# GNN kernel on one core: some rows of the two plain sum rounds are picked by TensorE, and three orders in the attention layers are changed

## The chip, the cores and the metric

The kernel runs on 1 core of one Trainium2 chip. The metric is the device time of one execution in microseconds, as the median of the runs. Engines are called as in the profile: PE is TensorE (PEld its weight loads), DVE is VectorE, ACT is ScalarE, POOL is GpSimd, SP is SyncE, which here only issues DMAs.

## What is computed

A graph of 3125 nodes with 64 features and 50000 edges (`src`, `dst`, sorted by `dst`) goes through four blocks. Each adds its result to `x` and normalizes the rows.

```
x = _layernorm(x + _L0_gnn_ref(...))   # three attention layers, each a softmax over a node's edges
x = _layernorm(x + _L1_gnn_ref(...))   # two layers with one 64x64 matrix for each of 65 edge types
x = _layernorm(x + _L2_gnn_ref(...))   # neigh = segment_sum(x[src], dst); (1 + eps) * x + neigh
x = _layernorm(x + _L3_gnn_ref(...))   # agg = segment_sum(x[src] * edge_weight, dst); two dense layers
```

The last two blocks each need one sum, over the edges of a node, of the rows `x[src]`, the second of them weighted. These are the two plain sum rounds of the change.

## The kernel before, in words

**Chunks, steps, halves.** The sorted edges are cut into 391 chunks of 128 (one edge on each partition), the nodes into 25 tiles of 128. A chunk that holds edges of two tiles is used twice, so there are 391 + 25 = 416 steps. Eight steps are a half (52 halves), 16 steps are an iteration of the attention layers (26 iterations). Eight chunks are a load (49 loads, the last of 7 chunks).

**A plain sum round** (`gin`, then `wgin`). SP stores `x` as a table in HBM (L531). POOL fetches each chunk's 128 rows by one indirect DMA (L573) into `rows`, a ring of 64 chunks in 8 parts (`gather_chunks`). ACT puts the indices of the next load into `idx_now` (L702, `stage_all`), for load j once half j - 5 is summed. DVE marks for each step which of a tile's 128 nodes each edge goes to: a 128x128 float32 one-hot, times the edge's weight in `wgin` (`one_hots`, L1161 and L1163, in `sum_round`), up to two halves ahead of PE. PE multiplies the one-hots with the fetched rows and adds into the tile's place in PSUM (`add` in `add_gathered`, L936); half j waits for the landing of load j. Four halves are left after the last load (L946), then DVE reads the sums (`read_sums`, L1218).

**The two rounds of the typed layers** (`rels`) use the same `gather_chunks` and `add_gathered` with another table. Ahead of each, PE makes that table (L982).

**An attention layer** (`gats`). PE and DVE project the nodes (`project`, L767, L1181). DVE then splits the nodes' logits into bf16 parts (`in_parts`, L1206 and L1211) and only then signals `table_ready` (L1236): SP stores the table (L502) and, behind it on the same queue, loads rows of node numbers (L486); PE clears its sums. POOL fetches 16 chunks for an iteration into a ring of 4 (L557). For an iteration i, ACT copies the fetched logits once landed (`take_logits`, L670), PE turns them (`turn_logits`, L853), DVE scans for maxima (L1255, L1257), PE looks up the nodes' logits (`look`, L861) and turns the maxima (L867), DVE forms the weights and the messages (up to `weighed`, L1285), and PE adds them one iteration later in two halves (`add`, L879 and L881). ACT keeps the sums at the chunks' ends (`ends_kept`, L647), which the next `add` waits for. Only in the first layer PE also waits for `table_ready` before it turns the keys (L824) that ACT copies and DVE compares in `segments` (L1087, L1089), and SP stores the first layer's table only after `segments`.

**Order.** Each engine runs its own list; the order on an engine is the order of the code, and engines wait for each other by counts of semaphores.

## Time and profile before

| | us |
|---|---|
| median of 3 runs | 4549.47 (4549.17 to 4550.09) |
| the profiled execution | 4550.93 |
| its span in the trace | 4549.1 |

| engine | busy us | share of the span | instructions |
|---|---|---|---|
| PE | 2428.0 | 53% | 12999 |
| PEld | 2099.6 | 46% | 13026 |
| DVE | 1723.0 | 38% | 4087 |
| ACT | 331.1 | 7% | 949 |
| POOL | 2719.1 | 60% | 2839 |

A row of a timeline gives the start in us, the duration, the engine, the line, the operation and its operands (out<-in by name, partitions x elements and type), how many equal instructions are merged, and in brackets the idle time of the engine just before and what ended it. "issue" is idle time for which the profile shows no wait. TensorE's granted clock is given as a share of 2.4 GHz, so 0.50 is its lower level of 1.2 GHz. The span of a POOL instruction is the writing of its descriptors, not the transfer.

### The profile page before, as it was taken

The numbers are of one execution on the slowest core, as the hardware profiler recorded it, in microseconds if no ns is written. First come the engines' busy times: TensorE is split into PE (matmuls) and PEld (weight loads), VectorE is DVE, ScalarE is ACT, GpSimd is POOL, SyncE is SP. The second block draws the span as 40 slices with busy tenths as digits, with TensorE's granted clock in tenths as the row PEclk, the third lists the DMA queues.
The fourth block names the chain that finished last, engine by engine and source line by source line (L and its number), as shares of the span: only waits on it lengthen the run. The fifth ranks groups of instructions, "written<-read, shape, count | busy, mean of one in ns | idle before, by whom it ended". The sixth has DMA issues, their size and how long they took to land.

```text
span 4549.1 us, 50659 instructions
## 1 busy us (share of the span) xinstructions
PE 2428.0 (53%) x12999; PEld 2099.6 (46%) x13026; DVE 1723.0 (38%) x4087; ACT 331.1 (7%) x949; POOL 2719.1 (60%) x2839
## 2 busy tenths in 40 slices
PE   5587665467663676649644449533343333433334
PEld 3477664466662666634444444333333333333333
DVE  5554334244333333355545565322231111322225
ACT  0000000000000000014100004100000000000000
POOL 0567770777743777730477750477757777577770
PEclk7555555555555555559655559655555555555555
DMA  1122220322212222308622218411111111111110
GB/s 30 38 62 57 57 48 21 65 55 57 55 26 52 56 57 55 70 15 340 186 51 51 51 31 330 144 26 26 26 18 32 26 26 26 25 26 26 26 26 8
DMA packets 192065, 273.33 MB, mean 60 GB/s; under 512 B 106161, under 2 KB 107721, under 8 KB 179493
## 3 DMA queue, kind: packets, MB, share of 16 engines
q0 software_dynamic: 90368, 97.84, 12.9%
q1 hardware_dynamic: 101625, 174.55, 11.5%
q8 instruction: 43, 0.70, 0.1%
q14 instruction: 29, 0.24, 0.0%
HBM read 161.45 MB, written 110.73 MB: 60 GB/s over the span
## 4 chain that ended last, share of the span: by engine, by line
POOL 54%; issue 20%; PE 15%; DVE 8%; DMA 2%; ACT 0%; POOLq 0%; SPq 0%; DVEq 0%; ACTq 0%
POOL ring L573 32%; POOL ring L557 22%; PE ps L982 6%; PE ps L936 2%; PE ps L838 1%; PE ps L767 1%; PE ps L879 1%; PE ps L757 1%; DVE onehot L1169 0%; PE ps L861 0%; DMA gat_nodes<-ends_table 0%; DVE arena L1282 0%; PE ps L881 0%; DVE arena L1285 0%; PE ps L802 0%
## 5 line engine op out<-in xcount | busy, mean ns | idle before, releaser
L557 POOL DMA_INDIRECT ring<-gat_table,idx_now x1248 | 1195.6, 958 | 641.9 <-issue 378.4
L936 PE MATMUL ps<-ring,onehot 128*128 x3328 | 761.2, 424 | 1236.1 <-DMA ring<-x_table,idx_now 660.5
L936 PEld LDWEIGHTS ps<-ring,onehot 128*128 128x128 f32 x3328 | 724.8, 330 | 1275.1 <-issue 1275.1
L573 POOL DMA_INDIRECT ring<-rel_table,idx_now x782 | 749.3, 958 | 603.2 <-ACT idx_now L702 365.5
L573 POOL DMA_INDIRECT ring<-x_table,idx_now x782 | 741.3, 948 | 321.4 <-issue 237.7
L879 PE MATMUL ps<-arena 128*128 128x80 f32 x2496 | 857.4, 447 | 60.5 <-issue 59.0
L879 PEld LDWEIGHTS ps<-arena 128*128 128x128 f32 x2496 | 681.1, 333 | 69.3 <-issue 69.3
L881 PEld LDWEIGHTS ps<-pick_ends,arena 128*88 128x88 f32 x2496 | 516.2, 267 | 0.0
L881 PE MATMUL ps<-pick_ends,arena 128*88 (+1 forms) x2496 | 467.0, 258 | 0.0
L1163 DVE TENSOR_SCALAR onehot<-iota,node_of,count 128x128 f32<-128x128 f32 x832 | 223.1, 370 | 402.6 <-PE ps L936 394.6
L982 PE MATMUL ps<-arena,x3T 128*128 128x512 bf16 (+1 forms) x1324 | 279.6, 368 | 3.0 <-ACT x3s L716 1.7
L1261 DVE TENSOR_REDUCE arena<-ps 128x128 f32<-128x384 f32 x156 | 87.0, 558 | 497.8 <-PE ps L861 497.8
L1163 DVE TENSOR_SCALAR onehot<-iota,node_of,weight 128x128 f32<-128x128 f32 x416 | 111.5, 367 | 395.4 <-PE ps L936 395.2
L853 PE MATMUL ps<-ident,arena 128*128 128x128 f32 x78 | 37.0, 474 | 415.5 <-ACT arena L670 415.5
L1161 DVE TENSOR_SCALAR onehot<-iota,node_of 128x128 f32<-128x128 f32 x416 | 87.7, 297 | 419.5 <-PE ps L936 419.3
L853 PEld LDWEIGHTS ps<-ident,arena 128*128 128x128 f32 x78 | 14.2, 182 | 427.2 <-ACT arena L670 371.5
L1255 DVE TENSOR_TENSOR_SCAN arena<-by_segment,ps 128x128 f32<-128x128 f32 (+1 forms) x78 | 32.8, 420 | 422.6 <-PE ps L853 422.6
L982 PEld LDWEIGHTS ps<-arena,x3T 128*128 128x128 bf16 x1350 | 128.8, 99 | 135.1 <-issue 6.0
L1154 DVE TENSOR_SCALAR onehot_T<-arena,part 128x1024 bf16<-128x1024 bf16 x208 | 106.0, 510 | 209.3 <-PE ps L925 173.8
L1417 DVE COPY arena<-ps 128x512 f32<-128x512 f32 x200 | 138.3, 692 | 114.7 <-PE ps L982 114.4
L1282 DVE TENSOR_TENSOR arena<-ps,node_sum 128x2048 f32<-128x2048 f32 x78 | 178.1, 2283 | 0.0
L861 PE MATMUL ps<-nodeq,onehot_T 128*128 x1248 | 121.4, 216 | 45.1 <-issue 42.4
(266 smaller groups left out, 1958.0 us busy)
## 6 DMA issues: line engine op xcount, KB each, us to landing
arena<-node_rows SPq DMA_DIRECT2D x208, 256.0 KB, 3.3
rel_table<-arena SPq DMA_DIRECT2D x48, 1056.0 KB, 4.0
rel_table<-arena SPq DMA_DIRECT2D x48, 1024.0 KB, 3.9
ring<-gat_table,idx_now POOLq DMA_INDIRECT x1248, 2.5
ring<-rel_table,idx_now POOLq DMA_INDIRECT x782, 2.5
ring<-x_table,idx_now POOLq DMA_INDIRECT x782, 2.4
arena<-in_L_gnn_W SPq DMA_DIRECT2D x4, 1040.0 KB, 8.6
gat_nodes<-ends_table SPq DMA_DIRECT2D x3, 1000.0 KB, 5.6
```

Of the source, the lines that this page charges most:

```text
L557: pool.indirect_dma_start(out=ring[:, b, k, :], out_offset=None, in_=gat_table, in_offset=bass.IndirectOffsetOnAxis(ap=idx_now[:, 2 * b + ...
L573: pool.indirect_dma_start(out=rows[:, b * HALF + k, :], out_offset=None, in_=table, in_offset=bass.IndirectOffsetOnAxis(ap=idx_now[:, b, k ...
L861: ins = pe.matmul(looked_ps[:, k, :], onehot_T[:, q, k, :], nodeq[:, 0, bass.ds(to[k], 3 * LOOK)], start=True, stop=True, skip_group_check ...
L879: pe.matmul(flat[:, bass.ds(to[k], D + 2 * HEADS)], edge_hot[:, a, s, :], msg[:, a, s, HEADS:], start=False, stop=False, skip_group_check= ...
L881: ins = pe.matmul(ends_ps[:, 4 * s:4 * s + 4], msg[:, a, s, :], pick_ends[:, bass.ds(i * RUN + s, 1), :].squeeze(1), start=True, stop=True ...
L936: ins = pe.matmul(flat[:, bass.ds(to[k], D)], onehot[:, q, k, :], rows_flat[:, bass.ds(row[k], D)], start=False, stop=False, skip_group_ch ...
L982: ins = pe.matmul(ps[:, bank_of(slot, n), 0:m], x3T[:, slot, turned, :], w_part[k][:, n * 512:n * 512 + m], start=k == 0, stop=k == 2)
L1154: v.tensor_scalar(onehot_T[:, q].rearrange("p k e -> p (k e)"), node_rows_in[:, slot, :], part[:, 0:1], None, ALU.is_equal).then_inc(r.tur ...
L1161: ins = v.tensor_scalar(onehot[:, q, k, :], iota[:], c(node_of), None, ALU.is_equal)
L1163: ins = v.tensor_scalar(onehot[:, q, k, :], iota[:], c(node_of), c(scale), ALU.is_equal, ALU.mult)
L1282: v.tensor_tensor(edge_hot[:, a], iota_ps.unsqueeze(1).broadcast_to([P, RUN, P]), node_sum[:, bass.ds(i * RUN, RUN)].unsqueeze(2).broadcas ...
L1417: v.tensor_copy(stage[:, slot, n * 512:(n + 1) * 512], ps[:, bank_of(slot, n), :]).then_inc(ex_.out_v.sem, 1)
```

## The change

In the two plain sum rounds, from load 4 to load 47, POOL fetches 7 chunks of a load instead of 8. The eighth chunks of four loads (a group; 11 groups in a round) are made on chip. A code in bf16 of each source number is written to HBM once in the setup; SP loads the codes of a group's 512 edges to all partitions; DVE compares them with the codes of the nodes of each of the 25 tiles (128x512 bf16); PE multiplies each such one-hot with the tile's rows of `x`, split into three bf16 parts (25 x 4 matmuls of 192 columns), and DVE adds the three parts into the ring's slots (`combine`). PE does the matmuls of the next group behind the first three `add`s of a group, DVE the compares of the group after that behind its one-hots.

In the attention layers three things move: `table_ready` is signalled right behind the projection, ahead of `in_parts`; ACT does `ends_kept(i - 1)` ahead of `take_logits(i + 1)`; and in the last iteration PE does both `add`s of the iteration before ahead of `turn_logits`.

```diff
+QUAD = 4
+GROUPS_T = (LOADS - 1) // QUAD
+CODE = 115 * P
+UNITS = (0, 9, 17, 25, 25)
...
+        tile_code = sb("tile_code", [P, TILES], I32)
+        tile_hot = arena[:, 0:2 * TILES * QUAD * P // 2].bitcast(BF16).rearrange("p (a t e) -> p a t e", a=2, t=TILES)
+        codes = arena[:, TILES * QUAD * P:TILES * QUAD * P + 2 * QUAD * P // 2].bitcast(BF16).rearrange("p (a e) -> p a e", a=2)
...
+        made_ps = [ps[:, 5 + q // 2, q % 2 * 3 * D:(q % 2 + 1) * 3 * D] for q in range(QUAD)]
...
+            def load_codes(r, g):
+                if g >= 3:
+                    r.tile_hot.wait(sp, TILES * (g - 2))
+                else:
+                    rels[1][1].finished.wait(sp, 1)
+                    r.tile_hot.wait(sp, 0)
+                sp.dma_start(codes[:, g % 2, :],
+                             code_rows.rearrange("(j k) e -> k j e", k=HALF)[HALF - 1:HALF, g * QUAD:(g + 1) * QUAD, :].broadcast_to([P, QUAD, P]))\
+                  .then_inc(r.codes_in[g % 2].sem, 16)
...
+            sp.wait_ge(codes_ready, 1)
+            sp.dma_start(code_rows.rearrange("(b p) e -> p b e", p=P),
+                         code_out[:, 0:EB * P // 2].bitcast(BF16).rearrange("p (b e) -> p b e", b=EB)).then_inc(codes_stored, 16)
...
             for r in (gin, wgin):
+                for g in range(1, 3):
+                    load_codes(r, g)
                 r.table_ready.wait(sp, 1)
                 sp.dma_start(x_table.rearrange("(t p) f -> p t f", p=P), x[:]).then_inc(r.table[0].sem, 16)
+                for g in range(3, GROUPS_T):
+                    load_codes(r, g)
...
                 def load(j, b, n):
+                    if r.mixed and not (isinstance(j, int) and (j < QUAD or j == LOADS - 1)):
+                        n = HALF - 1
                     r.staged.wait(pool, j + 1)
...
-                with pool.Fori(0, LOADS // PARTS) as i:
+                for b in range(PARTS):
+                    load(b, b, HALF)
+                with pool.Fori(1, LOADS // PARTS) as i:
                     for b in range(PARTS):
                         load(i * PARTS + b, b, HALF)
                 load(LOADS - 1, 0, SHORT)
...
                     if not (isinstance(i, int) and i >= ITERS - DEEP):
                         r.weighed.wait(act, i + 1)
                         stage_run(r, i + DEEP, b)
+                    if not first:
+                        ends_kept(i - 1)
                     if not (isinstance(i, int) and i == ITERS - 1):
                         take_logits(i + 1, (b + 1) % DEEP, j + (b + 1) // DEEP)
-                    if not first:
-                        ends_kept(i - 1)
...
                     first = isinstance(i, int) and i == 0
+                    if last:
+                        add(i - 1, (b - 1) % 2, 0)
+                        look(i * 2, 0)
+                        add(i - 1, (b - 1) % 2, 1)
+                        turn_logits(i, b, j)
+                        look(i * 2 + 1, 1)
+                        turn_maxima(i)
+                        return
                     turn_logits(i, b, j)
                     look(i * 2, 0)
...
+            def add_mixed(r, add):
+                def units(g, a, q):
+                    for t in range(UNITS[q], UNITS[q + 1]):
+                        r.tile_hot.wait(pe, g * TILES + (t + 1 - TILES))
+                        if t == 0:
+                            r.made.wait(pe, g - 1)
+                        for k in range(QUAD):
+                            ins = pe.matmul(made_ps[k], tile_hot[:, a, t, k * P:(k + 1) * P], x3[:, t, :],
+                                            start=t == 0 and k % 2 == 0, stop=t == TILES - 1, skip_group_check=True)
+                        if t == TILES - 1:
+                            ins.then_inc(r.units_done.sem, 1)
+                def eight(i, last):
+                    for b in range(PARTS):
+                        if b % QUAD == 0 and not (isinstance(i, int) and i == 0 and b == 0):
+                            r.made.wait(pe, i * 2 + b // QUAD)
+                        add(i * PARTS + b, b % 2, b, i * (16 * (HALF - 1)) + 16 * r.pool_rows(b, 1))
+                        if not (last and b >= QUAD):
+                            units(i * 2 + (b // QUAD + 1), (b // QUAD + 1) % 2, b % QUAD)
+                r.parts_ready.wait(pe, 1)
+                eight(0, False)
+                with pe.Fori(1, LOADS // PARTS - 1) as i:
+                    eight(i, False)
+                eight(LOADS // PARTS - 1, True)
+                for half in range(LOADS - 1, HV):
+                    add(half, half % 2, 0, 16 * r.pool_rows(0, LOADS // PARTS) + 16 * SHORT if half == LOADS - 1 else None)
...
+            if_code = lambda o, i: v.tensor_scalar(o, i, float(CODE), 65536.0, ALU.add, ALU.mult)
...
+            then(if_code(code_now.bitcast(I32), lists[:, 1].rearrange("p b e -> p (b e)")))
+            done(v.tensor_scalar(node_sum[:, 0:TILES], iota[:, 0:TILES], float(P), part[:, 0:1], ALU.mult, ALU.add))
+            then(v.tensor_copy(code_out[:, 0:EB * P // 2].bitcast(BF16), code_now))
+            v.sem_inc(codes_ready, 1)
+            then(if_code(tile_code[:], node_sum[:, 0:TILES]))
...
+            v.wait_ge(codes_stored, 16)
...
                 project(pj, D + 2 * HEADS, ((ht, 0, None), (sm[0], D + HEADS, None)))
+                v.sem_inc(r.table_ready.sem, 1)
...
                 in_parts(w1[:, :, 0:LOOK], tuple((0, m * LOOK) for m in range(3)))
-                v.sem_inc(r.table_ready.sem, 1)
...
+            def mixed_round(r, scale):
+                xin, mid, high, low = x[:], x3[:, :, 0:D], x3[:, :, D:2 * D], x3[:, :, 2 * D:]
+                def compare(g, a, q, loaded):
+                    if q == 0:
+                        r.codes_in[a].wait(v, loaded * 16)
+                        if not (isinstance(g, int) and g <= 2):
+                            r.units_done.wait(v, g - 2)
+                    for t in range(UNITS[q], UNITS[q + 1]):
+                        v.tensor_scalar(tile_hot[:, a, t, :], codes[:, a, :], tile_code[:, t:t + 1].bitcast(F32), None, ALU.is_equal)\
+                         .then_inc(r.tile_hot.sem, 1)
+                def mark(half, q):
+                    if not (isinstance(half, int) and half < 2):
+                        r.summed.wait(v, half - 1)
+                    one_hots(half * HALF, q, scale).then_inc(r.hot.sem, 1)
+                def combine(g, parity):
+                    r.units_done.wait(v, g)
+                    to = rows.rearrange("p (b k) c -> p b k c", k=HALF)
+                    for h in range(2):
+                        at = parity * QUAD + 2 * h
+                        ins = v.tensor_reduce(to[:, at:at + 2, HALF - 1, :],
+                                              ps[:, 5 + h, 0:2 * 3 * D].rearrange("p (k m c) -> p k c m", k=2, m=3), X, ALU.add)
+                    ins.then_inc(r.made.sem, 1)
+                def eight(i, last):
+                    for b in range(PARTS):
+                        mark(i * PARTS + b, b % 2)
+                        n, q = b // QUAD, b % QUAD
+                        if not last and q < 3:
+                            g = i * 2 + (n + 2)
+                            compare(g, n % 2, q, i + (n + 1))
+                        if q == 3 and not (last and n == 1):
+                            combine(i * 2 + (n + 1), (n + 1) % 2)
+                then(v.tensor_copy(high, xin))
+                then(v.tensor_tensor(w1, xin, high, ALU.subtract))
+                then(v.tensor_copy(mid, w1))
+                then(v.tensor_tensor(low, w1, mid, ALU.subtract))
+                v.sem_inc(r.parts_ready.sem, 1)
+                for q in range(3):
+                    compare(1, 1, q, 1)
+                eight(0, False)
+                with v.Fori(1, LOADS // PARTS - 1) as i:
+                    eight(i, False)
+                eight(LOADS // PARTS - 1, True)
+                for half in range(LOADS - 1, HV):
+                    mark(half, half % 2)
+                read_sums(r, u, D)
...
-            sum_round(gin, None)
+            mixed_round(gin, None)
...
-            sum_round(wgin, weight)
+            mixed_round(wgin, weight)
```

## Rows read from the trace of the kernel before

**Rows 1.** The page, part 4: the chain that ended last, by line

```profile
POOL ring L573 32%; POOL ring L557 22%; PE ps L982 6%; PE ps L936 2%; PE ps L838 1%; PE ps L767 1%; PE ps L879 1%; PE ps L757 1%; DVE onehot L1169 0%; PE ps L861 0%; DMA gat_nodes<-ends_table 0%; DVE arena L1282 0%; PE ps L881 0%; DVE arena L1285 0%; PE ps L802 0%
```

**Rows 2.** Busy time by window: the second attention layer and the first plain sum round

```profile
core 0: us, PE busy (x) PEld busy (x) DVE busy (x) ACT busy (x) POOL busy (x), PEclk, DMA share, GB/s
770.00:1370.00 600.00, 386.07 (x2219) 357.24 (x2219) 221.36 (x426) 38.26 (x137) 397.34 (x416) 0.50 0.25 50
3419.00:3925.00 506.00, 189.51 (x831) 180.73 (x831) 84.46 (x400) 8.97 (x47) 371.16 (x391) 0.50 0.14 25
```

**Rows 3.** The page, part 5: busy, mean ns | idle before, its releaser

```profile
L557 POOL DMA_INDIRECT ring<-gat_table,idx_now x1248 | 1195.6, 958 | 641.9 <-issue 378.4
...
L573 POOL DMA_INDIRECT ring<-x_table,idx_now x782 | 741.3, 948 | 321.4 <-issue 237.7
...
L1161 DVE TENSOR_SCALAR onehot<-iota,node_of 128x128 f32<-128x128 f32 x416 | 87.7, 297 | 419.5 <-PE ps L936 419.3
...
L1261 DVE TENSOR_REDUCE arena<-ps 128x128 f32<-128x384 f32 x156 | 87.0, 558 | 497.8 <-PE ps L861 497.8
```

**Rows 4.** Timeline of the first plain sum round: its start, middle and end

```profile
3413.57 3.22 DVE L1161 TENSOR_SCALAR onehot<-iota,node_of 128x128 f32<-128x128 f32 x16 [0.16 <-DVE x L1199]
...
3431.00 3.67 PE L936 MATMUL ps<-ring,onehot 128*128 x16 [29.33 <-DMA ring<-x_table,idx_now]
...
3600.09 0.94 POOL L573 DMA_INDIRECT ring<-x_table,idx_now  x1 [0.30 <-issue]
...
3601.41 3.67 PE L936 MATMUL ps<-ring,onehot 128*128 x16 [6.34 <-DMA ring<-x_table,idx_now]
...
3911.67 13.91 PE L936 MATMUL ps<-ring,onehot 128*128 x64 [5.33 <-DMA ring<-x_table,idx_now]
```

**Rows 5.** Timeline where the first typed layer begins: splitting x, first bf16 matmuls

```profile
2045.27 1.82 DVE L1406 CAST gat_nodes<-x 128x1600 bf16<-128x1600 f32 x1
...
2054.59 0.15 PEld L982 LDWEIGHTS ps<-arena,x3T 128*128 128x128 bf16 x1 [0.28 <-issue]
2055.02 0.15 PEld L982 LDWEIGHTS ps<-arena,x3T 128*128 128x128 bf16 x1 [0.28 <-issue]
```

**Rows 6.** Timeline inside the second attention layer

```profile
1090.86 0.48 DVE L1154 TENSOR_SCALAR onehot_T<-arena,part 128x1024 bf16<-128x1024 bf16 x1
...
1090.97 1.17 POOL L557 DMA_INDIRECT ring<-gat_table,idx_now  x1 [0.30 <-issue]
...
1101.26 0.30 ACT L670 COPY arena<-ring 128x128 f32<-128x128 f32 x1 [4.39 <-DMA ring<-gat_table,idx_now]
...
1102.66 1.04 PE L861 MATMUL ps<-nodeq,onehot_T 128*128 x8 [0.58 <-issue]
```

**Rows 7.** Timeline at the start of the second attention layer

```profile
786.37 0.37 DVE L1229 TENSOR_TENSOR small<-gat_nodes,small 128x200 f32<-128x200 f32 x1
...
791.71 0.37 SPq L502 DMA_DIRECT2D gat_table<-gat_nodes  x1
...
798.35 0.98 POOL L557 DMA_INDIRECT ring<-gat_table,idx_now  x1 [52.34 <-DMA gat_table<-gat_nodes]
```

**Rows 8.** Timeline of the first attention layer, where the keys are turned

```profile
94.62 5.58 PE L824 MATMUL ps<-ident,arena 128*128 128x128 f32 x26 [5.77 <-DVEq L1236]
...
100.65 3.60 DVE L1089 TENSOR_TENSOR arena<-arena 128x3302 f32<-128x3302 f32 x1 [6.13 <-ACT arena L640]
```

**Rows 9.** Timeline of PE and ACT at the end of the first attention layer

```profile
694.23 0.48 PE L853 MATMUL ps<-ident,arena 128*128 128x128 f32 x1 [6.40 <-ACT arena L670]
...
709.51 0.71 PE L879 MATMUL ps<-arena 128*128 128x80 f32 x2 [0.48 <-ACT work L647]
...
721.23 0.21 ACT L647 COPY work<-ps 88x64 f32<-88x64 f32 x1 [11.95 <-PE ps L881]
```

**Rows 10.** Timeline of DVE in the setup, before the new code

```profile
22.06 8.13 DVE L1038 TENSOR_SCALAR arena<-arena 128x512 bf16<-128x512 f32 x24
30.68 0.68 DVE L1040 TENSOR_REDUCE ends<-ps 24x1 f32<-24x512 f32 x1 [0.48 <-PE ps L793]
```

More of the change, by code:

```diff
@@ L177, in build @@
         idx_now = sb("idx_now", [P, PARTS, HALF], I32)
+        tile_code = sb("tile_code", [P, TILES], I32)
+        tile_hot = arena[:, 0:2 * TILES * QUAD * P // 2].bitcast(BF16).rearrange("p (a t e) -> p a t e", a=2, t=TILES)
+        codes = arena[:, TILES * QUAD * P:TILES * QUAD * P + 2 * QUAD * P // 2].bitcast(BF16).rearrange("p (a e) -> p a e", a=2)
+        code_now, code_out = (arena[:, n * EB * P:(n + 1) * EB * P] for n in (3, 0))
         nodeq = sb("nodeq", [P, 3, BANKS * 512], BF16)
@@ L250, in build @@
         node_rows = dram("node_rows", [STEPS, P], BF16)
+        code_rows = dram("code_rows", [EB * P, P], BF16)
         ends_table = dram("ends_table", [TILES * P + STEPS, D + 2 * HEADS])
@@ L305, in __init__ @@
                     self.staged = signal("listed", LOADS * m)
-                    self.gathered = [signal(f"gathered{b}", 16 * HALF * (LOADS // PARTS) * m + (16 * SHORT * m if b == 0 else 0))
-                                     for b in range(PARTS)]
+                    self.mixed = kind in ("sum", "weighted")
+                    turns = LOADS // PARTS
+                    landed = [16 * HALF * turns * min(m, 2) + 16 * self.pool_rows(b, turns) * max(m - 2, 0)
+                              + (16 * SHORT * m if b == 0 else 0) for b in range(PARTS)]
+                    self.gathered = [signal(f"gathered{b}", landed[b]) for b in range(PARTS)]
+                    if self.mixed:
+                        self.codes_in = [signal(f"codes_in{a}", 16 * ((GROUPS_T - 1 - a) // 2 + a) * (m - 2)) for a in range(2)]
+                        self.tile_hot = signal("tile_hot", TILES * (GROUPS_T - 1) * (m - 2))
+                        self.units_done = signal("units_done", (GROUPS_T - 1) * (m - 2))
+                        self.made = signal("made", (GROUPS_T - 1) * (m - 2))
+                        self.parts_ready = signal("parts_ready", m - 2)
                 if kind == "gat":
@@ L340, in __init__, with pool_rows @@
                     self.ends_back = signal("ends_back", 16 * m)
+            @staticmethod
+            def pool_rows(b, turns):
+                return (HALF - 1) * turns + (1 if b < QUAD else 0)
         class Projection:
@@ L378, in build @@
         ones_ready = sem("ones_ready")
+        codes_ready, codes_stored = sem("codes_ready"), sem("codes_stored")
         picks_ready, picked, edge_lists_ready = sem("picks_ready"), sem("picked"), sem("edge_lists_ready")
@@ L938, in add @@
                     ins.then_inc(r.summed.sem, 1)
+                if r.mixed:
+                    add_mixed(r, add)
+                    return
                 if counting:
```

## The prediction

> **What bounds the kernel now.** I read the chain that ended last first: by line, POOL's row gathers carry it, 32% of the span in the sum rounds of both kinds and 22% in the attention layers [rows 1]. The window view then shows that no engine is full in a plain sum round: in 506 us POOL is busy for 371, PE for 190, DVE for 84, and the granted clock is 0.50, the lower level [rows 2]. The rest of POOL's time is "issue": 741.3 us busy and 237.7 us of issue for 782 gathers, so one gather costs 1.252 us [rows 3], and 391 of them are 489 us of a round. The timeline agrees: each gather comes 0.30 us behind the last, while PE waits 6.34 us for the landing ahead of each half and needs 3.67 us for it [rows 4]. So a plain sum round lasts as long as POOL has gathers to issue, plus a tail. An attention layer is alike: 416 gathers at about the same pace [rows 2].
>
> **Fewer gathers.** A load falls from 8 gathers to 7 for loads 4 to 47: 44 a round, 88 in both. 88 x 1.252 = **-110.2 us**, if POOL stays the bound. A group of four loads then lasts 28 x 1.252 = 35.1 us instead of 40.1. What is late next is the question; PE, DVE, the queues and the new waits must each fit in 35.1 us.
>
> **PE.** A group adds 100 bf16 matmuls of 192 columns to four halves of 3.67 us, 14.7 us [rows 4]. The trace has none of that shape. The nearest row is the typed layer's bf16 matmul of 512 columns: two weight loads lie 0.43 us apart, which is 512 columns at 1.2 GHz, and each weight load, 0.15 us, is hidden beneath the matmul ahead of it [rows 5]. So 192 columns cost 0.16 us, a group 16 us, and PE 30.7 of 35.1 us. Lower end: the same at the clock's upper level, 0.08 us, since PE will be busier than the 0.50 rows; this changes nothing while POOL is the bound. Upper end: the weight load not hidden, 0.16 + 0.15 = 0.31 us. Eight matmuls of the attention lookup, with addresses from registers, took 1.04 us, 0.13 each [rows 6], so issuing fits too. I take 0.16, because the row is alike in type and in having a new weight load for each matmul. PE then falls behind by about 1 us in the first three halves of a group and catches up in the fourth, which has no such matmuls. Cost on the path: 0. Without the cover, PE binds from (35.1 - 14.7) / 100 = 0.204 us a matmul on.
>
> **DVE.** For a group: four halves of one-hots as before (87.7 us for 52 halves, 1.69 us each [rows 3]), 25 compares, and two reductions of 0.56 us by the row of the same size [rows 3]. The nearest compare is the setup's, 128x512 from float32 to bf16: 24 in 8.13 us, 0.34 each [rows 10]; the new one reads bf16, and 0.48 us for twice the width [rows 6] makes 0.24. 6.8 + 25 x 0.24 to 0.34 + 1.1 = 14 to 16.4 us of 35.1. Cost: 0.
>
> **The waits.** DVE's `combine` waits for the group's last matmul; queued behind it are the next half's one-hots, for which PE waits. PE has the `add` of the fourth half meanwhile (3.67 us), against 1.1 + 1.7 us. PE's wait for `made` stands ahead of the next half's `add`, which waits for its gathers anyway. SP gets 22 loads of codes and one store in the setup; in the sum rounds its queue holds nothing else but the two table stores, and each load has a group's time to land, with 0.14 of the DMA engines used [rows 2]. At a round's start DVE has four ops of 1.82 us to split x [rows 5], 25 compares and a half of one-hots: 7.3 + 6 to 8.5 + 1.7 = 15 to 17.5 us, against 17.4 us from the end of the norm to the first landing [rows 4]. Cost: 0. The tail (5.33 us for the landing, 13.91 us for four halves [rows 4]) stays.
>
> **What the compares do to POOL.** In the attention layer a gather that normally takes 0.94 us took 1.17 beside a DVE compare in bf16 of 0.48 us [rows 6]. The bounds: an attention iteration has 16 gathers, at a mean of 958 ns against 0.94 undisturbed [rows 3, 4], so its two such ops cost 0.29 us together, at most 0.14 each. In the sum rounds the mean is 948 ns; eight gathers lose 0.06 us to a burst of eight float32 one-hots, 0.008 each. The new compare lies between: bursts of 8 or 9 on end like the second, twice its bytes, half of the first's. I take 0.016, by the nearer row (the burst on the same engine beside the same gathers). 25 x 11 x 2 = 550 compares: **+8.8 us**, with ends 0 and 550 x 0.14 = 77.
>
> A rule speaks against this change. The Trainium skill, page "SBUF — State Buffer", section "Who interferes with whom", says that a VectorE op in a two-port mode holds the port pair that GpSimd also needs for the whole instruction, and GpSimd fully blocks. The 1.17 us gather agrees; the almost undisturbed gathers beside bursts of one-hots do not look like a block for the length of a burst.
>
> **The attention layers.** `table_ready` moves ahead of 5.3 us of DVE work (786.37 to 791.71), and POOL's first gather comes 6.6 us behind SP's store [rows 7]. In the second and third layer the table store, the loads of node numbers behind it on SP and PE's clearing all move up by 5.3 us; DVE's split is over before the first landing. POOL then issues without a break, so the layer ends 5.3 us sooner. In the first layer the store waits for `segments`, but PE's key transposes wait for the signal (5.77 us idle), and DVE idles 6.13 us for their copies [rows 8], more than the 5.3. Three layers: **-15.9 us**; lower end 0 for the first layer, -10.6.
>
> ACT's copy of the ends moves ahead of `take_logits`: ACT idled 4.39 us there for the gather [rows 6], and the copy takes 0.21 [rows 9]. Cost 0. In the last iteration PE idles 6.40 us until the last landing; now it does both halves of an `add` there. But they last 11.7 us (709.51 to 721.23), so the logits are turned at 687.8 + 11.7 = 699.5 instead of 694.23; of the 15.3 us that followed up to 709.51, half an add, 5.9 us, falls out of the way. 699.5 + 15.3 - 5.9 = 708.9 against 709.51 [rows 9]. I take **0**; ends -1.5 and +1.5 for three layers.
>
> **The setup.** Five small DVE ops come in where DVE idled 0.48 us for PE [rows 10]. At 0.34 us for a 512-wide one, about 1.4 us in all: **+0.9 us**. The wait for the codes' store stands some 30 us later.
>
> **The sum.** -110.2 + 8.8 - 15.9 + 0 + 0.9 = -116.4 us. The profiled execution took 4550.93 us (span 4549.1), so 4434.5; the median before stands 1.5 us under it: **4433 us**.
>
> **Rivals.**
>
> - *PE becomes the bound.* For it: 30.7 of 35.1 us is little slack, and PE also waits for a count every four matmuls. Against it: the hidden weight loads [rows 5]. Halfway to not hidden, at 0.22 us, a group takes 36.7 us: 22 x 1.6 = 35 us back, **4468 us**. At 0.31 it would exceed what the gathers cost before.
> - *The compares lock POOL out: slower.* If POOL stands still for the length of each burst, a group loses its 25 compares, 6 to 8.5 us [rows 6, 10], less the part of a gather that needs no port: by the gather that lost 0.23 us to an op of 0.48 [rows 6] some 0.25 us a burst. So about 6.5 us against the 5.0 saved: 22 x 1.5 = 33 us more, less the 15 of the other parts, **4567 us**. It decides against the change from 0.23 us a compare on (5.0 us and 0.7 for the attention part, over 25). Against it: the 0.008 us of the bursts in these very rounds, and 0.14 at most elsewhere [rows 3]. This is the case that the rule of the Trainium skill, page "SBUF — State Buffer", would give.
> - *The gathers removed buy nothing.* If something else paced POOL, say the staging by ACT, only the attention part stays: **4535 us**. Against it: 0.30 us between gathers, also across loads, with "issue" as the only cause [rows 3, 4].
>
> **How the numbers follow.** Forecast 72%; PE bound or a middling price of the compares 14%; locked out, or PE above 0.25 us, 8%; nothing bought 4%, half of it within 0.2%; other small changes 2%, half of them slower. The forecast's own range is 4418 (no price for the compares, a few us more at the ends of layers) to 4455 (about 0.05 us a compare). To leave out no more than 2 in 10 it reaches over the PE case: **4418 to 4490**. A measurement of this kernel can tell about 0.2%, 9 us, from no change: faster 0.88, same 0.03, slower 0.09.
>
> **What would show it.** Right: gathers in the plain rounds 694 instead of 782 with a mean near 955 ns; each round about 51 us shorter; POOL still 0.30 us behind itself; PE's matmuls of 192 columns near 0.16 us, or 0.08 with a higher granted clock; PE still idle for landings. The second and third layer's first gather 5.3 us sooner. Wrong: POOL idle for ACT's staging (PE late), gathers of 1.1 us and more beside the compares, PE waiting for DVE at the group's start, or a round that is no shorter.

## The result, and the profile after

The changed kernel took a median of **4464.85 us** (4452.8 to 4471.7, 4 runs) against 4549.32 us (4547.62 to 4550.09, 4 runs) on the same chip: ratio 0.9818, 95% interval 0.9807 to 0.983. It is 84 us faster; the forecast was 116. Its runs spread over 19 us, those of before over 2.5 (over 5 to 9 in the longer series below). The profiled execution took 4468.04 us (span 4466.2), which is 33.5 us above the 4434.5 of the sum.

The page's chain by line and its groups (part 4 and part 5, columns as in [rows 1] and [rows 3]):

```profile
POOL ring L620 32%; POOL ring L602 24%; PE ps L1070 6%; PE ps L887 1%; PE ps L816 1%; PE ps L993 1%; PE ps L928 1%; PE ps L806 1%; DVE onehot L1265 0%; DMA gat_nodes<-ends_table 0%; DVE arena L1378 0%; PE ps L851 0%; PE ps L960 0%; PE ps L930 0%; DMA gat_table<-gat_nodes 0%
...
L620 POOL DMA_INDIRECT ring<-x_table,idx_now x694 | 703.5, 1014 | 292.8 <-issue 210.6
...
L1019 PE MATMUL ps<-gat_nodes,arena 128*128 128x192 bf16 x2200 | 275.5, 305 | 0.0
```

POOL's gathers still carry the end (L620 was L573, L602 was L557). There are 694 in place of 782, and each still waits 0.30 us of "issue". But the mean of one is 1014 ns, where [rows 3] has 948. So a gather costs (703.5 + 210.6) / 694 = 1.317 us, and the two rounds' gathers lasted 914.1 us instead of 979.0: 64.9 us less, not 110.2.

The two plain sum rounds, from their first to their last gather (windows as in [rows 2]):

```profile
3403.00:3849.00 446.00, 266.15 (x1868) 252.52 (x1868) 177.55 (x699) 8.87 (x46) 339.97 (x347) 0.70 0.16 29
3887.00:4355.00 468.00, 278.75 (x1868) 263.89 (x1868) 196.93 (x699) 8.68 (x45) 362.18 (x347) 0.67 0.15 27
```

Both have 347 gathers, and PE is 60% busy in both, DVE 40 to 42%: neither is a bound. Yet they take 446 and 468 us, where 391 gathers took 489 and the sum gave 489 - 51 = 438.

The mean hides what happens. Of 694 gathers 667 last 0.94 us to under 1.1; 27 last 1.7 to 3.33. The timeline of the second round shows two of them (start, duration, engine; gathers and DVE's instructions only):

```profile
3898.15 0.94 POOL L620 DMA_INDIRECT ring<-x_table,idx_now  x1 [0.30 <-issue]
3899.40 3.33 POOL L620 DMA_INDIRECT ring<-x_table,idx_now  x1 [0.30 <-issue]
3899.47 2.44 DVE L1499 TENSOR_SCALAR arena<-arena,tile_code 128x512 bf16<-128x512 bf16 x9
...
3903.03 1.05 POOL L620 DMA_INDIRECT ring<-x_table,idx_now  x1 [0.30 <-issue]
3903.88 2.35 DVE L1499 TENSOR_SCALAR arena<-arena,tile_code 128x512 bf16<-128x512 bf16 x8
3904.39 0.95 POOL L620 DMA_INDIRECT ring<-x_table,idx_now  x1 [0.30 <-issue]
3905.64 0.94 POOL L620 DMA_INDIRECT ring<-x_table,idx_now  x1 [0.30 <-issue]
...
3908.15 3.06 POOL L620 DMA_INDIRECT ring<-x_table,idx_now  x1 [0.30 <-issue]
3908.21 2.18 DVE L1499 TENSOR_SCALAR arena<-arena,tile_code 128x512 bf16<-128x512 bf16 x8
```

A burst of nine compares runs from 3899.47 to 3901.91, and the gather that began 0.07 us ahead of it ends 0.82 us behind it: nearly all of its 0.94 us of work came after the burst. The same holds at 3908. Between them, at 3903.88, the other outcome: the gather was on its way, the burst ran beside it and the next, and the gathers took 1.05, 0.95 and 0.94 us. After the 25 compares at each round's start, which every gather that began beside them passed in 0.94 or 0.95 us, there are 60 bursts of eight or nine: 25 caught a gather, which then ended 0.1 to 0.2 us or 0.8 to 0.9 us behind the burst; 35 let all gathers pass. So a held gather stands at one of two points of its course, with some 0.82 us of it left or some 0.12: one that began 0.02 us into its burst (at 3564.44, 2.27 us long) ended 0.12 behind it. A caught burst runs at 0.272 us a compare (8 in 2.18), while one that lets gathers pass takes longer (9 in 2.8 us is common). The caught gathers began between 0.6 us before and 0.5 us after the start of their burst, as did some that passed.

Above the 0.945 us of an undisturbed gather, the gathers of the first round lost 11.9 us, those of the second 34.3, if the second gather of each round is left out: 46 us against the 8.8 of the sum.

The second gather of each round is held by something else. In the first round:

```profile
3403.58 0.94 POOL L620 DMA_INDIRECT ring<-x_table,idx_now  x1 [44.11 <-ACT idx_now L751]
3403.89 1.82 DVE L1529 TENSOR_TENSOR gat_nodes<-work,gat_nodes 128x1600 bf16<-128x1600 f32 x1
3404.83 1.71 POOL L620 DMA_INDIRECT ring<-x_table,idx_now  x1 [0.30 <-issue]
```

The last operation of the split of `x`, with two sources, lets the gather pass that was on its way and holds the one that begins beside it, until 0.82 us behind its own end. It is so in both rounds of every variant of the changed kernel, at 0.81 or 0.82 us, and costs 0.8 us a round here.

The attention part is as forecast in kind. First gathers of the three layers, after; before they came at 127.48, 798.35 [rows 7] and 1428.52:

```profile
123.31 1.09 POOL L602 DMA_INDIRECT ring<-gat_table,idx_now  x1 [118.51 <-DMA gat_table<-gat_nodes]
...
789.36 0.98 POOL L602 DMA_INDIRECT ring<-gat_table,idx_now  x1 [47.24 <-DMA gat_table<-gat_nodes]
...
1413.58 0.98 POOL L602 DMA_INDIRECT ring<-gat_table,idx_now  x1 [47.00 <-DMA gat_table<-gat_nodes]
```

They are 4.2, 9.0 and 14.9 us sooner, so each layer gives 4 to 6 us, and at the end of the third the kernel is 14.7 us ahead.

### The profile page after: what moved, and what is told of

It reads as the page before. It is cut to its first block, busy times and chain, and to the rows that moved or that the text cites. A ratio compares the mean times of both kernels' runs of the same rounds, so it can differ in the third digit from the quotient of the medians.

```text
span 4466.2 us, 55560 instructions
## 1 busy us (share of the span) xinstructions
PE 2621.6 (59%) x15225; PEld 2281.3 (51%) x15226; DVE 1916.1 (43%) x4693; ACT 332.3 (7%) x949; POOL 2680.5 (60%) x2751
## 3 DMA queue, kind: packets, MB, share of 16 engines
q1 hardware_dynamic: 113769, 177.57, 11.9%
## 4 chain that ended last, share of the span: by engine, by line
POOL 56%; issue 20%; PE 14%; DVE 7%; DMA 2%; POOLq 0%; ACT 0%; SPq 0%; DVEq 0%; ACTq 0%
POOL ring L620 32%; POOL ring L602 24%; PE ps L1070 6%; PE ps L887 1%; PE ps L816 1%; PE ps L993 1%; PE ps L928 1%; PE ps L806 1%; DVE onehot L1265 0%; DMA gat_nodes<-ends_table 0%; DVE arena L1378 0%; PE ps L851 0%; PE ps L960 0%; PE ps L930 0%; DMA gat_table<-gat_nodes 0%
## 5 line engine op out<-in xcount | busy, mean ns | idle before, releaser
L602 POOL DMA_INDIRECT ring<-gat_table,idx_now x1248 | 1195.9, 958 | 627.5 <-issue 379.1
L993 PE MATMUL ps<-ring,onehot 128*128 x3328 | 691.4, 395 | 975.2 <-DMA ring<-rel_table,idx_now 508.8
L993 PEld LDWEIGHTS ps<-ring,onehot 128*128 128x128 f32 x3328 | 656.9, 302 | 1015.7 <-issue 1015.7
L620 POOL DMA_INDIRECT ring<-rel_table,idx_now x782 | 748.2, 957 | 603.7 <-ACT idx_now L751 366.1
L620 POOL DMA_INDIRECT ring<-x_table,idx_now x694 | 703.5, 1014 | 292.8 <-issue 210.6
L1019 PE MATMUL ps<-gat_nodes,arena 128*128 128x192 bf16 x2200 | 275.5, 305 | 0.0
L1019 PEld LDWEIGHTS ps<-gat_nodes,arena 128*128 128x128 bf16 x2200 | 262.8, 128 | 9.4
```

What stands on the lines that cost most here:

```text
L602: pool.indirect_dma_start(out=ring[:, b, k, :], out_offset=None, in_=gat_table, in_offset=bass.IndirectOffsetOnAxis(ap=idx_now[:, 2 * b + ...
L620: pool.indirect_dma_start(out=rows[:, b * HALF + k, :], out_offset=None, in_=table, in_offset=bass.IndirectOffsetOnAxis(ap=idx_now[:, b, k ...
L993: ins = pe.matmul(flat[:, bass.ds(to[k], D)], onehot[:, q, k, :], rows_flat[:, bass.ds(row[k], D)], start=False, stop=False, skip_group_ch ...
L1019: ins = pe.matmul(made_ps[k], tile_hot[:, a, t, k * P:(k + 1) * P], x3[:, t, :], start=t == 0 and k % 2 == 0, stop=t == TILES - 1, skip_gr ...
```

## The experiments

**Theory 1:** a burst of back-to-back compares on DVE that comes at the wrong moment holds a gather for its whole length, and this is the missing time. **Rivals:** (2) the loads of codes or PE's reads slow the gathers; (3) each compare delays a gather by its own time, burst or not; (4) PE's or DVE's work and waits bind. Each kernel is compared with the kernel before on its own chip: 4546.67 us for a1 to a4, 4547.41 for the changed kernel again, c1, c2 and a5, 4549.92 for d1 to d4. "Long" counts gathers of the profiled execution over 1.5 us, without the second of each round, which takes 1.7 us or more in every variant of the changed kernel, a1 included.

| kernel | median us | spread us | ratio to before, 95% interval | mean gather us | long |
|---|---|---|---|---|---|
| changed, again | 4460.91 | 17 | 0.9805 (0.9791 to 0.9818) | 1.017 | 24 |
| a1 no compares | 4421.31 | 9 | 0.9724 (0.971 to 0.9737) | 0.950 | 0 |
| a2 one source in PSUM | 4421.71 | 9 | 0.973 (0.9717 to 0.9743) | 0.953 | 0 |
| a3 a break at each compare | 4421.94 | 11 | 0.9727 (0.9714 to 0.9741) | 0.959 | 0 |
| c1 break of the same kind | 4449.48 | 15 | 0.9778 (0.9764 to 0.9791) | 0.993 | 0 |
| c2 one break a burst | 4438.34 | 11 | 0.9759 (0.9746 to 0.9772) | 0.977 | 20 |
| d1 float32, 128 columns | 4433.61 | 14 | 0.9742 (0.9728 to 0.9755) | 0.964 | 4 |
| d2 float32, 256 columns | 4477.79 | 17 | 0.9842 (0.9828 to 0.9856) | 1.037 | 34 |
| d3 bf16, 128 columns | 4425.49 | 13 | 0.9728 (0.9715 to 0.9742) | 0.965 | 5 |
| d4 in turn with one-hots | 4436.94 | 9 | 0.9754 (0.9741 to 0.9767) | 0.972 | 6 |
| a4 attention edits alone | 4528.87 | 7 | 0.9963 (0.9949 to 0.9976) | 0.947 | |
| a5 orders alone | 4547.06 | 8 | 1.0 (0.999 to 1.0009) | | |

**a1: the compares left out.**

```diff
-v.tensor_scalar(tile_hot[:, a, t, :], codes[:, a, :], tile_code[:, t:t + 1].bitcast(F32), None, ALU.is_equal)\
- .then_inc(r.tile_hot.sem, 1)
+if isinstance(g, int) and g == 1:
...
+else:
+    for t in range(UNITS[q], UNITS[q + 1]):
+        v.tensor_reduce(small[:, 4, 100 + a * TILES + t:101 + a * TILES + t], small[:, 3, 100:101], X, ALU.add)\
+         .then_inc(r.tile_hot.sem, 1)
```

> Leaves out the comparing: of the changed kernel's 550 compares only the 25 of the first group are made (twice over, to fill both buffers); each other one is a one-element VectorE reduction that signals in its place. So the rows that TensorE picks are those of the first group all along; GpSimd's 694 gathers, the 22 loads of codes, TensorE's 2200 unit matmuls and all waits stay. Theory 1 (the compares, which lock GpSimd out while it writes descriptors, cost the some 46 us that the changed kernel lacks against the 4434 of its sum): 4415 to 4425 us, gathers of the two sum rounds with a mean of 0.94 to 0.96 us and none over 1.5. Rival 2 (the loads of the codes, or TensorE's reads of SBUF, slow the gathers): 4455 to 4470, the long gathers stay. Rival 4 (TensorE's or VectorE's own work and waits bind): 4450 to 4470, with gathers near 0.95 us and gaps between them.

4421.31 us, mean 0.950, none long: some 40 us faster than the changed kernel (34 to 43 by the ratios, since they ran on different chips), with all the codes' loads, PE's matmuls and the waits in place. Rival 2 falls, and rival 4 as far as PE and the waits go. DVE has less to do here, so whether its time binds is left to a2 and a3, in which it has more.

**a2: the tile's code from PSUM.**

```diff
+tile_code_ps = ps[:, 7, 0:TILES]
+then(v.tensor_copy(tile_code_ps, tile_code[:].bitcast(F32)))
...
-v.tensor_scalar(tile_hot[:, a, t, :], codes[:, a, :], tile_code[:, t:t + 1].bitcast(F32), None, ALU.is_equal)
+v.tensor_tensor(tile_hot[:, a, t, :], codes[:, a, :], tile_code_ps[:, t:t + 1].broadcast_to([P, QUAD * P]), ALU.is_equal)
```

> The same function; each of the 550 compares takes the tile's code from PSUM as a broadcast second operand, in place of a scalar operand beside the one source in SBUF. Each compare then takes longer, estimated 0.55 to 0.7 us where it took 0.26 to 0.29, so 14 to 17 us of VectorE's time per group of 35. Theory 1 (it is the kind of the instruction, a fast compare with a single source in SBUF, that keeps GpSimd from its descriptors, not how long VectorE is busy): 4415 to 4432 us, mean gather of the sum rounds 0.94 to 0.97. Rival 3 (any VectorE instruction delays a gather by its own time): twice the delay of the changed kernel or more, 4490 to 4520 us. Rival 2 (code loads, TensorE's reads): no change, 4455 to 4470.

The compares take 333.8 us in all where they lasted 162.4, and the kernel is faster by the same 40 us, so DVE's time doesn't bind either. A burst in the second round (timeline):

```profile
3998.00 4.86 DVE L1499 TENSOR_TENSOR arena<-arena,ps 128x512 bf16<-128x512 bf16 x8
3998.17 0.94 POOL L620 DMA_INDIRECT ring<-x_table,idx_now  x1 [0.30 <-issue]
3999.42 0.94 POOL L620 DMA_INDIRECT ring<-x_table,idx_now  x1 [0.30 <-issue]
...
4000.67 0.94 POOL L620 DMA_INDIRECT ring<-x_table,idx_now  x1 [0.30 <-issue]
4001.91 0.95 POOL L620 DMA_INDIRECT ring<-x_table,idx_now  x1 [0.30 <-ACT idx_now L751]
```

Four gathers run beside eight compares, each at 0.94 to 0.95 us. So how long DVE is busy does not delay them, and rival 3 falls in that form. The Trainium skill, page "SBUF — State Buffer", section "Who interferes with whom", says that a VectorE instruction with at most one SBUF input and no two-port mode does not contend with GpSimd; these rows agree.

**a3: a one-element reduction ahead of each compare.**

```diff
 for t in range(UNITS[q], UNITS[q + 1]):
+    v.tensor_reduce(small[:, 4, 100 + a * TILES + t:101 + a * TILES + t], small[:, 3, 100:101], X, ALU.add)
     v.tensor_scalar(tile_hot[:, a, t, :], codes[:, a, :], ...
```

> The same function; ahead of each of the 550 compares VectorE makes a one-element reduction of some 0.07 us, so that compares no longer stand back to back. Theory 1 with the burst as its unit (a gather that comes second waits for the whole run of back-to-back compares): a gather waits for one compare at most, so 550 short waits at the most in place of some 30 long ones, 4420 to 4440 us and no gather over 1.5 us. Rival 3 (each compare delays by its own length, burst or not): no change, 4455 to 4470, and the long gathers of 2 to 3.3 us stay.

4421.94 us, none long. DVE does all of the compares and 550 instructions more, and the kernel is 40 us faster. In the second round:

```profile
4008.31 0.14 DVE L1499 TENSOR_REDUCE small<-small 128x1 f32<-128x1 f32 x1
4008.37 0.34 DVE L1500 TENSOR_SCALAR arena<-arena,tile_code 128x512 bf16<-128x512 bf16 x1
4008.54 0.99 POOL L620 DMA_INDIRECT ring<-x_table,idx_now  x1 [0.30 <-issue]
4008.63 0.14 DVE L1499 TENSOR_REDUCE small<-small 128x1 f32<-128x1 f32 x1
4008.70 0.34 DVE L1500 TENSOR_SCALAR arena<-arena,tile_code 128x512 bf16<-128x512 bf16 x1
```

The gather came while a compare ran and lost 0.05 us, not the rest of the burst. So it is compares standing back to back that hold it.

**c0: the changed kernel beside c1, c2 and a5.**

> The changed kernel as it is, beside the next three on one chip. Theory 1 (each burst of eight or nine compares either catches one gather whole, or lets all pass): the some 27 caught bursts of 66 differ from run to run, so 4450 to 4472 us with a spread of 10 us or more, where the kernel without bursts spreads by under 10.

4452 to 4469 us: a spread of 17 us, where a1, a2 and a3 spread by 9 to 11 and the kernel before by 9 on this chip.

**c1: a break of the same kind,** the same compare on one element.

```diff
+    v.tensor_scalar(small[:, 4, 100 + a * TILES + t:101 + a * TILES + t].bitcast(BF16)[:, 0:1], codes[:, a, 0:1], tile_code[:, t:t + 1].bitcast(F32), None, ALU.is_equal)
     v.tensor_scalar(tile_hot[:, a, t, :], codes[:, a, :], ...
```

> The same function; ahead of each compare VectorE makes the same compare on one element in place of the one-element reduction. If the break is given by the reduction being another kind of instruction (with no fast two-port form), a one-element compare is no break: 4455 to 4475 us, long gathers of 2 us and more stay. If any short instruction in between breaks the burst, because its overhead leaves the port free: 4418 to 4430 us, as with the reduction.

Neither expectation held. No gather is long, so a one-element instruction of either kind ends a hold; but 101 gathers take 1.1 to under 1.4 us, as this one does:

```profile
4014.09 0.34 DVE L1500 TENSOR_SCALAR arena<-arena,tile_code 128x512 bf16<-128x512 bf16 x1
4014.09 1.23 POOL L620 DMA_INDIRECT ring<-x_table,idx_now  x1 [0.30 <-issue]
4014.35 0.21 DVE L1499 TENSOR_SCALAR small<-arena,tile_code 128x1 bf16<-128x1 bf16 x1
```

It lost 0.29 us, about one compare (0.26 us from its start to the next instruction's). Many small losses of this kind come to 31.7 us. Why the reduction leaves less of them (8.3 us in a3) stays open.

**c2: one break a burst,** after its fourth compare.

```diff
+    if t - UNITS[q] == 4:
+        v.tensor_reduce(small[:, 4, 100 + a * TILES + t:101 + a * TILES + t], small[:, 3, 100:101], X, ALU.add)
     v.tensor_scalar(tile_hot[:, a, t, :], codes[:, a, :], ...
```

> The same function; one one-element reduction per burst, after its fourth compare (66 of them in place of 550). Theory 1 (a caught gather waits for the compares back to back from where it came): a caught gather waits for at most four or five compares, 1.1 to 1.4 us in place of 2.2 to 2.4, so half of the some 44 us stays: 4435 to 4450 us and no gather over 2.4 us. If one break ends the hold for the whole burst and the catch is decided once at its start: 4435 to 4445 too, with fewer catches. If breaks only help when they stand between every two compares: 4455 to 4470.

4438.34 us, half of the loss, and 20 long gathers of at most 2.03 us. One of them:

```profile
4038.40 1.12 DVE L1501 TENSOR_SCALAR arena<-arena,tile_code 128x512 bf16<-128x512 bf16 x4
4038.67 1.67 POOL L620 DMA_INDIRECT ring<-x_table,idx_now  x1 [0.31 <-issue]
4039.44 0.14 DVE L1500 TENSOR_REDUCE small<-small 128x1 f32<-128x1 f32 x1
4039.51 1.20 DVE L1501 TENSOR_SCALAR arena<-arena,tile_code 128x512 bf16<-128x512 bf16 x4
```

It came 0.27 us into the first four compares, was held until the reduction at 4039.44, and then ran its course beside the other four: it ended 0.82 us behind the first four. The hold lasts to the end of the run of compares.

**d1, d2, d3: what of the compare holds.** The first two groups of a round keep their compares; each of the other 450 (the expectation's 500 was a miscount) becomes another operation, in the order d1, d2, d3:

```diff
-v.tensor_scalar(tile_hot[:, a, t, :], codes[:, a, :], tile_code[:, t:t + 1].bitcast(F32), None, ALU.is_equal)
+v.tensor_scalar(tile_hot[:, a, t, 0:256].bitcast(F32), codes[:, a, 0:256].bitcast(F32), tile_code[...], None, ALU.is_equal)
+v.tensor_scalar(tile_hot[:, a, t, :].bitcast(F32), codes[:, a, :].bitcast(F32), tile_code[...], None, ALU.is_equal)
+v.tensor_scalar(tile_hot[:, a, t, 0:P], codes[:, a, 0:P], tile_code[...], None, ALU.is_equal)
```

> Leaves out the comparing from the third group on: in place of each of those 500 compares VectorE makes a float32 comparison of 128 columns, of the width and type of the sum rounds' one-hots, into a part of the same buffer, so TensorE picks rows by meaningless one-hots. Everything else stays. The question is whether the row on which the prediction priced the compares (bursts of eight float32 one-hots of 128 columns) is of a kind that doesn't hold a gather. If the kind decides: no gather over 1.5 us but the rounds' first, 4418 to 4432 us. If any burst of eight or more one-source compares that follows a burst of one-hots holds: 4450 to 4470, with long gathers as in the changed kernel.

> As the kernel with 128 columns of float32, but with 256 columns: the bytes of the compares (512 columns of bf16). Leaves out the same. If an instruction's bytes, or its time at the port, decide: long gathers of 2 us and more, 4445 to 4470 us. If the type decides (float32 never holds): 4418 to 4432 us.

> As the changed kernel, but from the third group on each compare is made for 128 of its 512 columns only (bf16, same buffer), so most of the codes aren't compared. If the type bf16 decides, whatever the size: long gathers, of the length of the shorter bursts. An estimate from the compares' own row (0.272 us apart for 512 columns) is 0.12 to 0.2 us apart, so 1 to 1.6 us a burst, half the loss, 4435 to 4450 us. If the bytes decide (short instructions leave the port free between them): 4418 to 4430 us, no gather over 1.5 but the rounds' first.

The 4 and 5 long gathers of d1 and d3 all lie in the first two groups, beside the compares that were kept. Beside the 450 others d1 and d3 have none, d2 has 28 in 54 bursts. (d1 and d2, at 4433.61 and 4477.79 us, lie 2 and 8 us above the ranges that were expected for this outcome.) One burst of d1 (L1504 is the operation put in):

```profile
4011.84 1.68 DVE L1504 TENSOR_SCALAR arena<-arena,tile_code 128x128 f32<-128x128 f32 x8
4012.08 0.94 POOL L620 DMA_INDIRECT ring<-x_table,idx_now  x1 [0.30 <-issue]
4013.32 1.01 POOL L620 DMA_INDIRECT ring<-x_table,idx_now  x1 [0.30 <-issue]
```

and one of d2:

```profile
4022.85 2.44 DVE L1504 TENSOR_SCALAR arena<-arena,tile_code 128x256 f32<-128x256 f32 x9
4022.89 3.22 POOL L620 DMA_INDIRECT ring<-x_table,idx_now  x1 [0.30 <-issue]
```

So neither the type nor the burst decides, but the width: 256 columns of float32 hold as 512 of bf16 do, the same 1024 bytes a partition, and 128 columns of either type do not. The gathers pass, although those bursts too are back to back (8 in 1.68 us, 0.21 each). An instruction's bytes and its time (0.18 to 0.21 us against 0.27) were not told apart, and where between 512 and 1024 bytes the limit lies was not tried. That a short instruction leaves free what POOL needs, before the next begins, would explain it; no row shows this.

**d4: the same instructions in another order,** a compare and a one-hot in turn.

```diff
-mark(i * PARTS + b, b % 2)
...
 if not last and q < 3:
...
-    compare(g, n % 2, q, i + (n + 1))
+    both(i * PARTS + b, b % 2, i * 2 + (n + 2), n % 2, q, i + (n + 1))
+else:
+    mark(i * PARTS + b, b % 2)
```

and in `both`:

```diff
+for n in range(UNITS[q + 1] - UNITS[q]):
+    t = UNITS[q] + n
+    v.tensor_scalar(tile_hot[:, a, t, :], codes[:, a, :], ...).then_inc(r.tile_hot.sem, 1)
+    if n < HALF:
+        ins = v.tensor_scalar(onehot[:, slot, n, :], iota[:], c(node_of), ...)
```

> The same function and the same instructions as the changed kernel: in the halves that have both, compares and one-hots are made in turn, one of each, in place of eight one-hots and then eight or nine compares. Theory 1 (the hold lasts as long as compares stand back to back, and float32 one-hots don't hold): a one-hot between two compares is a break like the reduction, 4420 to 4435 us. If one-hots and compares hold as one chain: no change or worse, 4460 to 4480.

4436.94 us, just above the expected range. In the weighted round it works fully (mean gather 0.947, none long); in the unweighted one the mean is 0.992 and six gathers take 1.5 to 1.8 us. There a one-hot takes 283 ns, in the weighted round 343 ns. That the shorter one is a worse break is a guess and wasn't tried by itself.

**a4 and a5: the attention edits.** a4 is the kernel before with the three edits of the attention layers and nothing else; a5 lacks the first of the three (the earlier `table_ready`) and has the two orders alone.

> The kernel before with only the three edits of the attention layers (table_ready signalled ahead of the splitting into parts, ScalarE's and TensorE's orders changed); both plain sum rounds gather all eight chunks as before. If the sum of the prediction holds in this part: 4549 - 15 = 4534 us (4532 to 4537). If the gain of 14.7 us seen by the end of the third layer came in part from elsewhere: over 4538. No kernel here should be slower than before.

> The kernel before with only the two changed orders in the attention layers (ScalarE's and TensorE's), without the earlier table_ready and without any change of the sum rounds. The prediction gave these 0 us with ends of 1.5 either way: as before, within 2 us. If the 17.8 us that the three edits gave together came in part from the orders: 2 to 8 us under before.

a4: 17.8 us under before, by its interval 11 to 23, and a little below the expected times. a5: 0.35 us under, nothing that shows (its interval reaches 4 to 5 us either way). So the signal moved earlier gives the gain.

Part of the 17.8 may be chance. In the first projection (71 to 80 us) the granted clock was 0.50 in the profiled executions of before, the changed kernel, a1 and a3, and 1.00 in those of a2, a4 and a5. No edit of a5 acts ahead of its first gather, which yet came at 120.18 us, 7.3 sooner than before. The two profiled executions with 1.00 there, a4 (4525.5) and a5 (4539.85), differ by 14.4 us, those with 0.50, before and the changed kernel, by 14.7 at the end of the attention layers.

## Why the prediction was right, and where it was wrong

- **What bounds, and the gathers removed: right.** 0.30 us of "issue" between gathers stayed. Without the holds the sum rounds give what was forecast: a2 stands 107.2 us below a4 on one chip, and they differ in just the sum rounds and the setup (-110.2 + 0.9 = -109.3). From first to last gather a2's rounds lasted 436.6 and 435.4 us, before they lasted 490.0 and 489.0.
- **PE: right that it does not bind.** 2200 matmuls took 275.5 us, 0.125 each, between the two values given (0.16 and 0.08), at a granted clock of 0.67 to 0.70.
- **DVE and the waits: right at 0, but for 1.6 us.** Within the rounds POOL never waited for ACT's staging (346 gaps add up to 105.4 us in either round, 0.30 each), and DVE was 40 to 42% busy. Only the split of `x` cost something that was put at 0, the 0.8 us of each round's second gather.
- **The compares: this step failed, in its size.** "I take 0.016, by the nearer row" gave +8.8 us; the profiled execution lost 46, 0.084 a compare, within the ends 0 and 77. The row chosen was a burst of eight float32 one-hots of 128 columns: alike in place, engine and burst, but d1 and d2 show that just its width makes it harmless. The compares have its number and twice its bytes, and the price between is not a blend: below some width nothing is held, above it the burst is. The other row, a gather of 1.17 us beside one operation of 2048 bytes [rows 6], was of the kind that holds; it showed a single operation and not what eight on end do. Its times already had the mark of a hold: that gather ended 0.80 us behind the operation (1092.14 against 1091.34), as the held ones here end 0.82 behind their burst. The difference, some 37 us, is more than the whole miss of 33.5; the other steps together came out some 4 us better.
- **The rival "the compares lock POOL out": right in its mechanism, too dear in its price.** It let every burst hold a gather; 25 of 60 did. The Trainium skill, page "SBUF — State Buffer", section "Who interferes with whom", says that whoever issues first gets the shared ports for the whole instruction and the other fully blocks. The passing gathers beside stretched bursts agree with the order deciding. The caught ones differ in length: they wait for eight or nine instructions (2.18 to 2.45 us), not for one (0.272 us), and the measurement decides. a1 and a2 put the price of it here at some 40 us (34 to 43).
- **The attention layers, -15.9: right.** 14.7 in the trace with the setup's cost in it, 14.4 to 17.8 in a4; the orders 0, as forecast.
- **The range held by luck.** 4464.85 lies within 4418 to 4490, but above 4455, where the forecast's own range ended. The part above was there for PE as the bound, which did not come; that it also covered compares of 0.084 us is luck. What came is the "middling price of the compares", which together with PE had 14%, and the sign "gathers of 1.1 us and more beside the compares" was one of being wrong. The other sign, a mean gather near 955 ns, did not follow from the prediction's own sum (948 ns and 8.8 us over 694 gathers make 961); it came out at 1014.

What stays open: what decides whether a burst catches a gather, and why the second round had 18 caught bursts and the first 7 (18 and 6 in the repeat).

a2 and a3 compute the reference's function and beat both kernels: 0.973 of before, some 40 us under the change as it was made.

## What to carry to other kernels

Before moving work to VectorE beside GpSimd's gathers, look in the timeline for single long gathers, not for the mean: 25 of 694 carried 43 of the 46 us. Price a neighbour by a row with its own width and run length; a narrower one may cost nothing and still say nothing. Where wide compares with one source must run in bursts, put a one-element reduction between them or read one operand from PSUM: slower on VectorE, and faster for the kernel.

## What the runs showed of the hardware

- Compares on DVE of 1024 bytes a partition, with one source, in SBUF like the result, and back to back, held a gather to the end of the run of them (up to 2.45 us for nine) in 25 of 60 bursts; of 512 or 256 bytes none of 54 bursts did, and none did with a second operand in PSUM (a2).
- One DVE operation with two sources in SBUF (128x1600, 1.82 us) held the gather that began beside it until 0.82 us behind its end, twice in each variant of the changed kernel.
- PE's half of eight float32 products took 3.67 us before, at a granted clock of 0.50 [rows 2, 4]. With the new matmuls between, PE went from 37 to 60% busy and the granted clock of a round to 0.67 to 0.70 (0.50 in a4's first round, without them), a mean over stretches at either level; at the upper one such a half took 1.99 us (from a2's timeline of the second round):

```profile
3999.60 1.99 PE L993 MATMUL ps<-ring,onehot 128*128 x16 [1.34 <-DMA ring<-x_table,idx_now]
```

  The two levels are 1.2 and 2.4 GHz. So the added work made the work that was there cheaper, which the prediction left out: it cost nothing here, since PE was not the bound.
